# A recommender tower on one core: where the low parts of the one-hot tables are made, and where tile 3's Gram matrices and tile 2's first layer stand on TensorE

## The chip, the cores and the metric

The kernel runs on one core of one Trainium2 chip. The metric is the device time of one execution in microseconds. The profile shows one more execution, whose span is read from the trace. The metric counts somewhat more than the span does.

## What is computed

A batch of 512 samples is worked through. Each sample has 26 ids, one into each of 26 tables of 128-wide float32 rows, and one dense row of 128 features. The 27 vectors of a sample are multiplied with one another (a 27 by 27 Gram matrix), the 351 products above its diagonal stand beside the dense row and a second copy of it, and three layers follow.

```
e = jnp.stack([tbl_0[ids[:, 0]], ..., tbl_25[ids[:, 25]]], axis=1)
combined = jnp.concatenate([dense[:, None, :], e], axis=1)
interactions = jnp.einsum('bnd,bmd->bnm', combined, combined)[:, triu_i, triu_j]
h = jnp.concatenate([dense, interactions, dense], axis=1)
h = jnp.maximum(h @ W_top1 + b_top1, 0.0)
h = jnp.maximum(h @ W_top2 + b_top2, 0.0)
y = h @ W_top3
```

## The kernel before

**Two ways to a row.** Twelve tables of 1000 rows are "hot": they are read whole, and their rows are picked by a matrix product with a one-hot matrix. The other 14 ("cold") fields are gathered row by row by GpSimd's indirect transfers (line 309), 14 for each of the four tiles of 128 samples, 56 in all, in the order of the tiles. TensorE turns them in groups of four, four, four and two fields (`turn`, line 528).

**The hot tables.** A table has eight chunks of 128 rows. ScalarE rounds it to the matmul's type (`high_part`, lines 450 to 457: table_hi). VectorE subtracts that from the table (`low_part`, line 344: table_lo), in two halves of four chunks each. For each chunk TensorE multiplies both the high and the low part with the one-hot of the chunk (lines 544 and 546, function `hot`). Tables 0 and 1 go one after the other. From then on tables go in pairs (tables 2 and 3 are pair 1, up to tables 10 and 11, pair 5): chunk c of one, chunk c of the other, then chunk c+1. VectorE makes the one-hots of both tables of a pair in one instruction for each of chunks 0 to 6 (line 332), ScalarE that of chunk 7 (line 431). There is one buffer for each chunk, so VectorE makes chunk c of the next pair once TensorE has used chunk c of this one (`hot_used`). Within a pair, VectorE's order is written out in the code: the one-hots of chunks 0 to 3, first half of the low part of the first table, one-hot 4, first half of the second table's, one-hot 5, second half of the first, one-hot 6, second half of the second. A low part waits for the high part of its table (`hi_ready`). TensorE's first matmul of a low part waits for that half (`lo_ready`). A table buffer is loaded anew once its low part is made (SyncE, line 262).

**After the tables.** A list `work` sets the order of TensorE's work, and VectorE and ScalarE walk the same list for the copies that belong to it. In it ("gram", t, k) is a quarter of the Gram matrices of tile t (line 566, 32 products, each of which the trace shows as two matmuls), ("turn", t, j) is the turning of group j of tile t, and ("one", t, o), ("two", t, o) and ("three", t, 0) are the layers, where o is a block of 128 outputs. A "one" is a product with the dense rows (line 577) and three with the pairs (line 593). VectorE copies turned groups (line 386), the odd quarters of the Gram matrices (line 395) and keeps the layers (lines 380 and 376). ScalarE copies the even quarters (line 498).

**The way of the pairs.** Once the four quarters of a tile are copied, SyncE and ScalarE write them to memory (line 231), and when all of it is there they read it back in another layout (line 253). Only then can ("one", t, 0) run its products with the pairs. For the last tile this stands at the end: TensorE runs the dense products of tile 3 (("dense", 3, o)) and layers two and three of tile 2 in that time.

Of the kernel before, what the change touches and what calls it, by code (L numbers as in the profile page):

```python
# [36 lines left out]
def dlrm_tower(nc, ids, hot_ids, dense, hot_tables, tables, w1_in, w2_in, vec_in, scratch, out):  # L37
# [20 lines left out]
    GANGS = 4  # L58
# [20 lines left out]
    lows = [(s, i) for s in (0, 1) for i in range(PARTS[s])]  # L79
    lows += [(2 * p + s, i) for p in range(1, PAIRS) for i in range(2) for s in (0, 1)]  # L80
    low_at = {u: n + 1 for n, u in enumerate(lows)}

    SPLITS = 4

# [8 lines left out]
    with ExitStack() as ctx:  # L93
# [3 lines left out]
        def ps(name, shape, dt):  # L97
            return ctx.enter_context(nc.psum_tensor(name, shape, dt))
# [27 lines left out]
        gram = [ps(f"gram{i}", [P, 4 * P], F32) for i in range(GANGS)]  # L126
# [37 lines left out]
        def one(t):  # L164
            return [("one", t, o) for o in range(O1)]

        def rest(t):
            return [("two", t, 0), ("two", t, 1), ("three", t, 0)]

        work = []  # L170
        for k in range(GANGS):
            work += [("pick", None, 2 * k), ("pick", None, 2 * k + 1), ("gram", 0, k)]
        for k in range(GANGS):
            work += [("gram", 1, k), ("turn", 2, k)]
        for k in range(GANGS):
            work += [("gram", 2, k), ("one", 0, k)]
        work += [("two", 0, 0), ("two", 0, 1), ("turn", 3, 0), ("three", 0, 0)] + one(1)
        work += [("turn", 3, 1), ("two", 1, 0), ("two", 1, 1), ("one", 2, 0), ("one", 2, 1), ("turn", 3, 2), ("three", 1, 0),
                 ("turn", 3, 3)]
        work += [("gram", 3, 0), ("one", 2, 2), ("gram", 3, 1), ("gram", 3, 2), ("one", 2, 3), ("gram", 3, 3)]  # L180
        work += [("dense", T - 1, o) for o in range(O1)] + rest(2) + one(3) + rest(3)
        layers = [u for u in work if u[0] in ("one", "two", "three")]
        acc_number = {u: n for n, u in enumerate(layers)}
# [24 lines left out]
        def group_number(t, j):  # L208
            return NG * t + j
# [47 lines left out]
        @block.sync  # L257
        def _(sp):
            def load_table(s):
                if s >= TABLES:  # L260

                    sp.wait_ge(lo_ready, low_at[s - TABLES, PARTS[s - TABLES] - 1])
                sp.dma_start(table[:, s % TABLES, :, :],
                             hot_tables[:, s * C:(s + 1) * C, :]).then_inc(table_landed[s], 16)

            sp.dma_start(ids_i[:], ids.rearrange("(p t) f -> p t f", t=T)).then_inc(ids_landed, 16)
            half = C // HALVES
            sp.dma_start(table[:, 0, 0:half, :], hot_tables[:, 0:half, :]).then_inc(half_landed, 16)
            sp.dma_start(table[:, 0, half:C, :], hot_tables[:, half:C, :]).then_inc(table_landed[0], 16)
            load_hot_ids(sp, 1)  # L270
            for s in range(1, S):
                if s >= AHEAD:

                    sp.wait_ge(table_landed[s - AHEAD], 16)
                load_table(s)
                if s == 2:
                    load_hot_ids(sp, 2)
                if s == 3:
                    load_hot_ids(sp, 3)
                if s == 5:  # L280
                    sp.dma_start(dense_t[:], dense).then_inc(dense_landed, 16)
            sp.dma_start(w1[:], w1_in).then_inc(w1_landed, 16)
            sp.dma_start(w2[:], w2_in).then_inc(rest_landed, 16)
            sp.dma_start(vec[:], vec_in).then_inc(rest_landed, 16)

            for t in range(T):
                write(sp, t, (0, 1))
                repack(sp, t, (0, 1) if t == T - 1 else range(REPACKS))

            sp.wait_ge(acc_kept, len(layers))  # L290
            sp.dma_start(out.rearrange("(a b) o -> a (b o)", a=1),
                         y[:].rearrange("a p t -> a (p t)")).then_inc(out_written, 16)
            sp.wait_ge(out_written, 16)
# [20 lines left out]
        @block.vector  # L314
        def _(dve):
            dve.wait_ge(iota_ready, 1)
            nc.vector.tensor_copy(row_of[:], row_of_i[:]).then_inc(rows_ready, 1)
            dve.wait_ge(rows_ready, 1)

            def ids_there(s):  # L320

                if s in (0, *IDS_FIRST):
                    dve.wait_ge(hot_ids_landed[(0, *IDS_FIRST).index(s)], 16)

            def one_hot_made(s, c):
                nc.vector.tensor_scalar(one_hot[:, c, s % 2, :], ids_bc[:, s, :], row_of[:, c:c + 1], None,  # L326
                                        ALU.is_equal).then_inc(hot_dve, 1)

            def one_hots_made(p, c):

                dve.wait_ge(hot_used, max(used_at[2 * p - 2, c, None], used_at[2 * p - 1, c, None]))
                nc.vector.tensor_scalar(one_hot[:, c, :, :], ids_bc[:, 2 * p:2 * p + 2, :], row_of[:, c:c + 1], None,  # L332
                                        ALU.is_equal).then_inc(hot_dve, 1)

            def low_part(s, i):
                if s == 0:
                    dve.wait_ge(hi_ready, i * HALVES // PARTS[0] + 1)
                elif i == 0:
                    dve.wait_ge(hi_ready, s + HALVES)
                    if s >= SPLITS:  # L340

                        dve.wait_ge(hot_used, used_at[s - SPLITS, C - 1, None])
                cs = slice(i * C // PARTS[s], (i + 1) * C // PARTS[s])
                nc.vector.tensor_tensor(table_lo[:, s % SPLITS, cs, :], table[:, s % TABLES, cs, :],  # L344
                                        table_hi[:, s % SPLITS, cs, :], ALU.subtract).then_inc(lo_ready, 1)

            ids_there(0)
            for c in range(3):
                one_hot_made(0, c)
            for i in range(PARTS[0]):  # L350
                low_part(0, i)
            for c in range(3, C - 1):
                one_hot_made(0, c)
            ids_there(1)
            for c in range(C - 1):
                one_hot_made(1, c)
                if c in (1, 4):
                    low_part(1, c // 4)
            for p in range(1, PAIRS):
                ids_there(2 * p)  # L360
                for c in range(C - 1):
                    one_hots_made(p, c)
                    if c >= 3:
                        low_part(2 * p + (c - 3) % 2, (c - 3) // 2)

            dve.wait_ge(w1_landed, 16)
            nc.vector.tensor_tensor(w1[:, 0, :], w1[:, 0, :], w1[:, 1, :], ALU.add).then_inc(w1_ready, 1)

            def layer_kept(kind, t, o):
                n = acc_number[kind, t, o]  # L370
                dve.wait_ge(acc_ready, n + 1)
                if n == 0:

                    dve.wait_ge(rest_landed, 32)
                if kind == "three":
                    last = nc.vector.tensor_copy(y[0:1, :, t].rearrange("a (g s) -> a s g", s=4),
                                                 layer_bank(kind, t, o)[0:1, :].rearrange("a (s g) -> a s g", s=4))
                else:
                    to, bias = (h1, o) if kind == "one" else (h2, O1 + o)
                    last = nc.vector.tensor_scalar(to[:, t % 2, o, :], layer_bank(kind, t, o), vec[:, bias:bias + 1], 0.0,  # L380
                                                   ALU.add, ALU.max)
                last.then_inc(acc_kept, 1)

            def group_kept(t, j):
                dve.wait_ge(group_turned, group_number(t, j) + 1)
                nc.vector.tensor_copy(slots(t, 1 + S + 4 * j, len(groups[j])),
                                      group_bank(t, j)[:, 0:len(groups[j]), :].rearrange("d n (g s) -> d n g s", s=Q)).then_inc(group_kept_dve, 1)

            def pairs_moved(t, k):
                g = GANGS * t + k  # L390
                dve.wait_ge(gram_ready, g + 1)
                if k == 1 and t >= 2:

                    dve.wait_ge(written[t - 2], 16 * Q)
                nc.vector.tensor_copy(gram_place(g), gram_bank(g)).then_inc(moved_dve, 1)  # L395

            for kind, t, i in work:
                if kind == "turn":
                    group_kept(t, i)
                elif kind == "gram":  # L400
                    if i % 2:
                        pairs_moved(t, i)
                elif kind in ("one", "two", "three"):
                    layer_kept(kind, t, i)
# [291 lines left out]
```

## Time and profile before

| | us |
|---|---|
| median of three timed runs | 120.61 |
| the three runs | 121.64, 118.88, 120.61 |
| the profiled execution | 118.26 |
| its span in the trace | 116.4 |
| mean granted clock of TensorE over the span | 0.971 |
| TensorE busy with matmuls | 104.2 (90%) |
| TensorE busy with weight loads | 89.5 (77%) |
| VectorE busy | 63.5 (55%) |
| GpSimd busy | 61.8 (53%) |
| ScalarE busy | 40.1 (34%) |

The span is shorter than the profiled execution's own time by 1.9 us, which lie around it. TensorE is busy for most of the span. The question for each edit is where TensorE waits, and whether the work ahead of the last transfers gets shorter. A granted clock of 1.00 is 2.4 GHz, 0.50 is 1.2 GHz.

### The profile page before, as it was taken

Reading aid. Unit: us, or ns where it says so; the run is one execution under the profiler, and the core shown is the slowest. Engines: PE = TensorE matmul, PEld = TensorE weight load, DVE = VectorE, ACT = ScalarE, POOL = GpSimd, SP = SyncE. Lnnn points to the kernel's source line nnn. Section 1 sums busy time; section 2 is a strip of 40 time slices with the busy share of each in tenths; the row PEclk is TensorE's granted clock in tenths of the full one; section 3 lists DMA queues with packets and bytes.
Section 4 is the critical chain, followed back from the end, with each engine's and each line's share of the span. In section 5 each row is a group of like instructions: output and inputs, shape, how many; then the busy total and the mean of one; then the engine's idle time right before and its main releaser. Section 6 shows DMA issues by size and latency. Waiting matters only on the chain.

```text
span 116.4 us, 3492 instructions
## 1 busy us (share of the span) xinstructions
PE 104.2 (90%) x1536; PEld 89.5 (77%) x1536; DVE 63.5 (55%) x121; ACT 40.1 (34%) x63; POOL 61.8 (53%) x63
## 2 busy tenths in 40 slices
PE   5999938999999999999999958799999989981992
PEld 5957716888888888899999846789899878951990
DVE  0299999898899998990010425122545532230232
ACT  5089929716929929846203100100000011000000
POOL 2388987777877768777777777777200000000000
PEclk9999997799999999999999999999999999999599
DMA  2999997844826991121221535642620000053000
GB/s 38 287 371 400 394 394 221 301 162 117 304 77 165 428 350 55 45 51 45 68 51 51 194 76 131 205 108 51 197 65 2 0 6 6 0 158 62 0 0 1
DMA packets 8241, 16.41 MB, mean 141 GB/s; under 512 B 4257, under 2 KB 4513, under 8 KB 7970
## 3 DMA queue, kind: packets, MB, share of 16 engines
q1 hardware_dynamic: 5776, 11.48, 29.2%
q0 software_dynamic: 1792, 3.67, 11.1%
q10 hardware_dynamic: 658, 1.03, 2.8%
q8 instruction: 12, 0.20, 0.7%
q14 instruction: 3, 0.02, 0.1%
HBM read 14.41 MB, written 1.77 MB: 139 GB/s over the span
## 4 chain that ended last, share of the span: by engine, by line
PE 73%; DVE 13%; DMA 8%; issue 2%; ACTq 1%; ACT 1%; SPq 0%
PE gram L566 15%; PE acc L546 9%; PE turned L544 8%; PE acc L544 8%; PE turned L546 8%; PE acc L593 7%; PE acc L604 5%; DMA table<-in_hot 4%; DVE one_hot L326 4%; PE acc L577 3%; DVE table_lo L344 3%; DVE one_hot L332 3%; PE turned L528 3%; PE gram L528 3%; PE turned L593 2%
## 5 line engine op out<-in xcount | busy, mean ns | idle before, releaser
L309 POOL DMA_INDIRECT rows<-in_tbl,ids_i x56 | 61.0, 1089 | 19.8 <-issue 16.8
L332 DVE TENSOR_SCALAR one_hot<-ids_bc,row_of 128x1024 fp32r<-128x1024 int16 x35 | 26.1, 757 | 2.0 <-PE turned L546 1.2
L544 PE MATMUL turned<-one_hot,table_hi 128*128 128x512 f32 (+1 forms) x64 | 23.7, 378 | 0.3 <-ACT table_hi L455 0.3
L546 PE MATMUL turned<-one_hot,table_lo 128*128 128x512 f32 (+1 forms) x64 | 23.0, 367 | 0.0
L566 PE MATMUL gram<-vecs_t 128*27 128x27 f32 x1024 | 18.2, 226 | 3.1 <-issue 1.9
L566 PEld LDWEIGHTS gram<-vecs_t 128*27 128x27 f32 x1024 | 16.1, 150 | 5.7 <-issue 2.9
L546 PE MATMUL acc<-one_hot,table_lo 128*128 128x512 f32 (+1 forms) x48 | 17.6, 380 | 2.3 <-DVE table_lo L344 2.3
L544 PE MATMUL acc<-one_hot,table_hi 128*128 128x512 f32 (+1 forms) x48 | 17.8, 384 | 0.0
L380 DVE TENSOR_SCALAR h<-acc,vec 128x128 f32<-128x128 f32 x20 | 7.0, 351 | 19.1 <-PE acc L593 13.9
L344 DVE TENSOR_TENSOR table_lo<-table,table_hi 128x512 fp32r<-128x512 f32 (+1 forms) x26 | 16.4, 639 | 0.1
L498 ACT ACTIVATE gram_s<-gram 128x216 f32<-128x216 f32 x8 | 2.8, 351 | 39.3 <-PE gram L566 39.3
L544 PEld LDWEIGHTS turned<-one_hot,table_hi 128*128 128x128 f32 x64 | 12.0, 188 | 3.1 <-DVE one_hot L326 0.6
L546 PEld LDWEIGHTS turned<-one_hot,table_lo 128*128 128x128 f32 x64 | 12.1, 189 | 2.1 <-DVE table_lo L344 0.5
L546 PEld LDWEIGHTS acc<-one_hot,table_lo 128*128 128x128 f32 x48 | 9.7, 201 | 4.4 <-DVE table_lo L344 3.2
L450 ACT ACTIVATE table_hi<-table 128x1024 fp32r<-128x1024 f32 x11 | 11.3, 1053 | 2.8 <-DMA table<-in_hot 2.8
L395 DVE COPY gram_s<-gram 128x216 f32<-128x216 f32 x8 | 3.1, 382 | 14.7 <-PE gram L566 14.7
L544 PEld LDWEIGHTS acc<-one_hot,table_hi 128*128 128x128 f32 x48 | 9.7, 201 | 1.3
L593 PE MATMUL acc<-pairs,w 117*128 117x128 f32 x72 | 10.0, 275 | 0.0
L593 PEld LDWEIGHTS acc<-pairs,w 117*128 117x128 f32 x72 | 9.0, 192 | 0.0
L442 ACT ACTIVATE vecs_t<-gram 128x512 f32<-128x512 f32 (+1 forms) x8 | 4.4, 548 | 11.0 <-PE gram L528 11.0
L604 PE MATMUL acc<-h,w 128*128 128x128 f32 x64 | 7.9, 276 | 0.0
L326 DVE TENSOR_SCALAR one_hot<-ids_bc,row_of 128x512 fp32r<-128x512 int16 x14 | 5.9, 477 | 3.5 <-DMA ids_bc<-in_hot_ids 3.5
(41 smaller groups left out, 90.7 us busy)
## 6 DMA issues: line engine op xcount, KB each, us to landing
table<-in_hot SPq DMA_DIRECT2D x11, 512.0 KB, 6.0
w<-in_W_top SPq DMA_DIRECT2D x1, 1280.0 KB, 7.2
ids_bc<-in_hot_ids SPq DMA_DIRECT2D x1, 1024.0 KB, 8.6
rows<-in_tbl,ids_i POOLq DMA_INDIRECT x56, 3.6
scratch<-gram_s SPq DMA_DIRECT2D x8, 108.0 KB, 2.1
scratch<-gram_s ACTq DMA_DIRECT2D x8, 108.0 KB, 2.4
pairs<-scratch SPq DMA_DIRECT2D x4, 156.0 KB
table<-in_hot SPq DMA_DIRECT2D x2, 256.0 KB, 4.5
```

The costliest lines, as they stand in the source:

```text
L309: pool.indirect_dma_start(rows[:, t % RINGS, COLD.index(f), :], None, tables[f], bass.IndirectOffsetOnAxis(ap=ids_i[:, t, f:f + 1].bitcast ...
L326: nc.vector.tensor_scalar(one_hot[:, c, s % 2, :], ids_bc[:, s, :], row_of[:, c:c + 1], None, ALU.is_equal).then_inc(hot_dve, 1)
L332: nc.vector.tensor_scalar(one_hot[:, c, :, :], ids_bc[:, 2 * p:2 * p + 2, :], row_of[:, c:c + 1], None, ALU.is_equal).then_inc(hot_dve, 1)
L344: nc.vector.tensor_tensor(table_lo[:, s % SPLITS, cs, :], table[:, s % TABLES, cs, :], table_hi[:, s % SPLITS, cs, :], ALU.subtract).then_ ...
L380: last = nc.vector.tensor_scalar(to[:, t % 2, o, :], layer_bank(kind, t, o), vec[:, bias:bias + 1], 0.0, ALU.add, ALU.max)
L450: nc.scalar.activation(table_hi[:, s % SPLITS, :, :], table[:, s % TABLES, :, :], ACT.Copy).then_inc(hi_ready, 1)
L528: last = nc.tensor.transpose(group_bank(t, j)[:, i, :], rows[:, t % RINGS, COLD.index(f), :], ident[:])
L544: nc.tensor.matmul(hot_bank(s, h), table_hi[:, s % SPLITS, c, :], picked, start=(c == 0), stop=False)
L546: nc.tensor.matmul(hot_bank(s, h), table_lo[:, s % SPLITS, c, :], picked, start=False, stop=(c == C - 1)).then_inc(hot_used, 1)
L566: last = nc.tensor.matmul(gram[k][G * s:G * s + N, i * N:i * N + N], one, one, start=True, stop=True)
L593: last = nc.tensor.matmul(bank, w1[0:R, 2 + c, oc], pairs[:, t % 2, :, c * G:c * G + G], start=False, stop=(c == 2))
L604: last = nc.tensor.matmul(bank, w2[:, c, oc], h1[:, t % 2, c, :], start=(c == 0), stop=(c == O1 - 1))
```

## The change

Two orders are written in another way. In the loop over pairs, VectorE makes the low parts behind the one-hots of chunks 0, 1, 3 and 4 instead of 3, 4, 5 and 6. The order among the four is the same.

In the list `work`, the quarters of tile 2 and the first layer of tile 0 are interleaved in another way; turns 2 and 3 of tile 3 are moved ahead of ("two", 1, 1); the third layer of tile 1 stands behind the first quarter of tile 3; and the four blocks of ("one", 2, ·), two of which stood before tile 3's Gram matrices and two between their quarters, now stand two between the quarters and two behind the last.

```diff
+
+    LOW_BEHIND = (0, 1, 3, 4)
...
-        for k in range(GANGS):
-            work += [("gram", 2, k), ("one", 0, k)]
+        work += [("gram", 2, 0), ("gram", 2, 1), ("one", 0, 0), ("gram", 2, 2), ("one", 0, 1), ("gram", 2, 3), ("one", 0, 2),
+                 ("one", 0, 3)]
         work += [("two", 0, 0), ("two", 0, 1), ("turn", 3, 0), ("three", 0, 0)] + one(1)
-        work += [("turn", 3, 1), ("two", 1, 0), ("two", 1, 1), ("one", 2, 0), ("one", 2, 1), ("turn", 3, 2), ("three", 1, 0),
-                 ("turn", 3, 3)]
-        work += [("gram", 3, 0), ("one", 2, 2), ("gram", 3, 1), ("gram", 3, 2), ("one", 2, 3), ("gram", 3, 3)]
+        work += [("turn", 3, 1), ("two", 1, 0), ("turn", 3, 2), ("turn", 3, 3), ("two", 1, 1)]
+        work += [("gram", 3, 0), ("three", 1, 0), ("gram", 3, 1), ("one", 2, 0), ("gram", 3, 2), ("one", 2, 1), ("gram", 3, 3)]
+        work += [("one", 2, 2), ("one", 2, 3)]
         work += [("dense", T - 1, o) for o in range(O1)] + rest(2) + one(3) + rest(3)
...
                 for c in range(C - 1):
                     one_hots_made(p, c)
-                    if c >= 3:
-                        low_part(2 * p + (c - 3) % 2, (c - 3) // 2)
+                    if c in LOW_BEHIND:
+                        n = LOW_BEHIND.index(c)
+                        low_part(2 * p + n % 2, n // 2)
```

VectorE, pair 1, in the order of its instructions. Before:

```order
L332 TENSOR_SCALAR one_hot<-ids_bc,row_of 128x1024 x4
L344 TENSOR_TENSOR table_lo<-table,table_hi 128x512
L332 TENSOR_SCALAR one_hot<-ids_bc,row_of 128x1024
L344 TENSOR_TENSOR table_lo<-table,table_hi 128x512
L332 TENSOR_SCALAR one_hot<-ids_bc,row_of 128x1024
L344 TENSOR_TENSOR table_lo<-table,table_hi 128x512
L332 TENSOR_SCALAR one_hot<-ids_bc,row_of 128x1024
L344 TENSOR_TENSOR table_lo<-table,table_hi 128x512
```

The same pair on VectorE with the change (lines are two further down):

```order
L334 TENSOR_SCALAR one_hot<-ids_bc,row_of 128x1024
L346 TENSOR_TENSOR table_lo<-table,table_hi 128x512
L334 TENSOR_SCALAR one_hot<-ids_bc,row_of 128x1024
L346 TENSOR_TENSOR table_lo<-table,table_hi 128x512
L334 TENSOR_SCALAR one_hot<-ids_bc,row_of 128x1024 x2
L346 TENSOR_TENSOR table_lo<-table,table_hi 128x512
L334 TENSOR_SCALAR one_hot<-ids_bc,row_of 128x1024
L346 TENSOR_TENSOR table_lo<-table,table_hi 128x512
```

The first low part has three one-hots fewer ahead of it, and the same instructions remain: seven one-hots and four low parts in a pair.

TensorE, from the turning of group 2 of tile 3 (the first row) to the dense products of tile 3 (the last). Before, with the two "one" blocks of tile 2 that stood ahead of it:

```order
L577 MATMUL acc<-dense_t,w 128x128
L593 MATMUL acc<-pairs,w 128x128 x3
L528 MATMUL turned<-ident,rows 128x128 x4
L610 MATMUL acc<-h,vec 1x128 x2
L528 MATMUL turned<-ident,rows 128x128 x2
L566 MATMUL gram<-vecs_t 27x27 x32
L577 MATMUL acc<-dense_t,w 128x128
L593 MATMUL acc<-pairs,w 128x128 x3
L566 MATMUL gram<-vecs_t 27x27 x64
L577 MATMUL acc<-dense_t,w 128x128
L593 MATMUL acc<-pairs,w 128x128 x3
L566 MATMUL gram<-vecs_t 27x27 x32
```

With the change, from the six turned fields of groups 2 and 3 on (lines are three further down):

```order
L531 MATMUL turned<-ident,rows 128x128 x6
L607 MATMUL acc<-h,w 128x128 x4
L569 MATMUL gram<-vecs_t 27x27 x32
L613 MATMUL acc<-h,vec 1x128 x2
L569 MATMUL gram<-vecs_t 27x27 x32
L580 MATMUL acc<-dense_t,w 128x128
L596 MATMUL acc<-pairs,w 128x128 x3
L569 MATMUL gram<-vecs_t 27x27 x32
L580 MATMUL acc<-dense_t,w 128x128
L596 MATMUL acc<-pairs,w 128x128 x3
L569 MATMUL gram<-vecs_t 27x27 x32
L580 MATMUL acc<-dense_t,w 128x128
```

Ahead of the last quarter stand two "one" blocks of tile 2 where there were four, and half of layer two of tile 1 stands between the last turned group and the first quarter.

## Rows read from the trace of the kernel before

**Rows 1.** The page, TensorE's granted clock in 40 slices of the span.

```profile
PEclk9999997799999999999999999999999999999599
```

**Rows 2.** Windows: us, then each engine's busy time, PEclk, DMA share, GB/s.

```profile
14.45:18.68 4.23, 1.95 (x7) 0.97 (x6) 4.23 (x8) 1.95 (x3) 3.58 (x3) 0.99 0.99 381
18.68:22.08 3.40, 3.40 (x10) 2.68 (x8) 3.40 (x6) 3.40 (x8) 2.53 (x3) 0.51 0.69 198
...
104.30:107.26 2.96, 0.11 (x2) 0.00 (x0) 0.36 (x1) 0.00 (x0) 0.00 (x0) 1.00 0.32 66
107.26:109.90 2.64, 2.64 (x12) 2.64 (x13) 0.35 (x1) 0.00 (x0) 0.00 (x0) 0.52 0.00 0
```

**Rows 3.** Timeline of TensorE (start, us), pair 1's waits, starts of pairs 2, 4, 5.

```profile
16.60 0.49 PE L546 MATMUL acc<-one_hot,table_lo 128*128 128x512 f32 x1 [1.75 <-DVE table_lo L344]
...
17.87 0.50 PE L546 MATMUL acc<-one_hot,table_lo 128*128 128x512 f32 x1 [0.53 <-DVE table_lo L344]
...
26.99 0.48 PE L544 MATMUL turned<-one_hot,table_hi 128*128 128x512 f32 x1
...
42.73 0.48 PE L544 MATMUL turned<-one_hot,table_hi 128*128 128x512 f32 x1
...
50.94 0.37 PE L544 MATMUL acc<-one_hot,table_hi 128*128 128x256 f32 x1
```

**Rows 4.** The chain that ended last, VectorE in pair 1: start, us.

```profile
13.30 2.65 DVE one_hot L332 x4
15.95 0.60 DVE table_lo L344
```

**Rows 5.** Timeline of VectorE, where the one-hots of pair 2 begin.

```profile
20.27 2.07 DVE L332 TENSOR_SCALAR one_hot<-ids_bc,row_of 128x1024 fp32r<-128x1024 int16 x3
```

**Rows 6.** Timeline of ScalarE: high part of table 3, and of tables 10 and 11.

```profile
12.31 1.05 ACT L450 ACTIVATE table_hi<-table 128x1024 fp32r<-128x1024 f32 x1
...
43.51 2.00 ACT L450 ACTIVATE table_hi<-table 128x1024 fp32r<-128x1024 f32 x2
```

**Rows 7.** Timeline of TensorE, a Gram quarter of tile 1, broken off.

```profile
69.23 0.31 PE L566 MATMUL gram<-vecs_t 128*27 128x27 f32 x8 [1.30 <-issue]
```

**Rows 8.** Timeline of TensorE, layers of tile 2 and quarters of tile 3.

```profile
90.31 0.39 PE L577 MATMUL acc<-dense_t,w 128*128 128x128 f32 x2
...
92.09 0.60 PE L528 MATMUL turned<-ident,rows 128*128 128x128 f32 x4
...
93.15 0.44 PE L528 MATMUL turned<-ident,rows 128*128 128x128 f32 x2
94.11 1.08 PE L566 MATMUL gram<-vecs_t 128*27 128x27 f32 x64 [0.52 <-DVE vecs_t L386]
```

**Rows 9.** Timeline of VectorE between turn 2 and quarter 0 of tile 3.

```profile
93.34 0.35 DVE L376 COPY y<-acc 1x128 f32<-1x128 f32 x1
93.63 0.42 DVE L386 COPY vecs_t<-turned 128x256 f32<-128x256 f32 x1
```

**Rows 10.** The chain again: a "one" at full clock, then the end.

```profile
90.69 0.67 PE acc L593 x6
...
101.62 2.48 DMA scratch<-gram_s
...
104.80 2.42 DMA pairs<-scratch
...
111.83 1.84 PE acc L604 x16
```

**Rows 11.** Timeline of TensorE, its last work ahead of the last transfer.

```profile
103.52 0.89 PE L610 MATMUL acc<-h,vec 128*1 128x128 f32 x4
```

**Rows 12.** The last gather: timeline of GpSimd, and its time to landing.

```profile
81.28 0.94 POOL L309 DMA_INDIRECT rows<-in_tbl,ids_i  x1 [0.30 <-issue]
...
DMA to landing us min/median/max: 3.2/3.2/3.2
```

## The prediction

> **What bounds the kernel now.** I read the page's slices first. TensorE's granted clock stands at its full level nearly everywhere and dips in two places: in slices 7 and 8, and in the third slice from the end [rows 1]. The windows put numbers on them. From 18.68 to 22.08 the clock is 0.51, which is the 1.2 GHz level. In the stretch before, 14.45 to 18.68, TensorE was busy for 1.95 of 4.23 us [rows 2]. Near the end it worked for 0.11 of 2.96 us and then started at 0.52 [rows 2]. So TensorE sets the pace, and it loses time where it waits and again where it restarts at half clock. The timeline names the first waits: 1.75 and 0.53 us for VectorE's low parts, both in pair 1, which begins at 14.45 [rows 3]. The chain of waits names the second: the writing and reading back of tile 3's pairs, ending at 107.22 [rows 10].
>
> **Low parts, pair 1.** Pair 1 lasts from 14.45 to 26.99, which is 12.54 us. Pair 4, which like pair 1 has two turned groups in it, lasts from 42.73 to 50.94, 8.21 us [rows 3]. The excess is 4.33 us: 2.28 of waits, about 1.6 of half clock (3.40 us for eight matmuls that take half of it elsewhere, rows 2) and the rest restarts.
> With the change VectorE begins the pair at 13.30 as before. A one-hot takes 2.65/4 = 0.66 and a low part 0.60 [rows 4]. The first low part is done at 13.30 + 0.66 + 0.60 = 14.56 instead of 16.55. TensorE wants it after one matmul of 0.23 (8.21 us for 32 matmuls and two turns), at 14.68: no wait. The second low part is done at 14.56 + 1.26 = 15.82. Its high part is there at 13.36 [rows 6], so VectorE does not stall on it. TensorE wants it at 14.45 + 3 x 0.23 = 15.14 and waits 0.7 where it waited 2.28 in all. Later one-hots come at 16.5, 17.1, 18.3, 19.6 and 20.3, while TensorE, 0.92 us to a chunk, asks for chunk 2 at 17.0 and for chunk 6 at about 21.1: no wait. TensorE is then busy for over four fifths of the stretch in which it was busy for under half, and I take it that the clock stays up. The excess that is left is 0.7 and a restart of 0.2. Saved: 4.33 - 0.9 = 3.4 us. Bounds: 4.3 if nothing is left of the excess, and 0 if something else holds pair 1.
> The clock rests on a judgement. The Trainium skill, "TensorE: Matmul & The Clock Gate", Part 1, says that the gate halves the clock after an idle stretch and gives it back after sustained work. This trace is harsher than "idle": the clock fell with no gap over 1.75 us. By the page the short gap that is left costs nothing, as in my sum. By the row I can't exclude it, which is a rival below.
>
> **Pairs 2 to 5.** Nothing is added here: VectorE has 7 x 0.66 + 4 x 0.60 = 7.0 us of work in a pair (before, its last part ends as the next pair begins at 20.27 [rows 5]) against TensorE's 7.9 to 8.2, so it keeps its lead when TensorE moves 3.4 us forward. What is new is that a low part may come up for work before its high part is there, and VectorE is in order, so six one-hots stand behind it. The tightest place is pair 5. VectorE gets there at 20.3 + 3 x 7.05 = 41.4 and wants the high part of table 10 at 42.1. ScalarE had it at 43.51 + 1.0 = 44.5 [rows 6] and follows TensorE, so 41.1 now. One us of room, and even a stall would first eat VectorE's lead over TensorE (pair 5 starts at 47.5). Cost: nothing.
>
> **Tile 2's quarters.** The same blocks in another order; two quarters now stand side by side. I take zero. In the rows a quarter can break off with nothing to wait for: 1.30 us of "issue" with eight matmuls left [rows 7]. So the bound is 1.3 us lost, and as much gained if that wait goes.
> The Trainium skill, "Runtime: NRT & Kernel Launch", Instruction fetch mechanics, says that the fetching of instructions in blocks is mostly hidden behind issue. By it the order costs nothing. The trace has this one wait that it does not cover.
>
> **Turns 2 and 3 of tile 3.** Before, turn 2 begins at 92.09 and quarter 0 at 94.11, with 0.52 of waiting for VectorE's copy of turn 3 [rows 8]. VectorE copies turn 2, then y, then turn 3, and y takes 93.63 - 93.34 = 0.29 of it [rows 9]. Now y is behind, so the copies end 0.3 earlier, and half of a layer two covers them on TensorE instead of a layer three. That half is no new work. I take 0.4 of the 0.52. Bounds 0 and 0.5. The third layer is now between quarters 0 and 1, with its input kept during quarter 0.
>
> **Layer one of tile 2.** Two blocks took 92.09 - 90.31 = 1.78 us ahead of tile 3's quarters [rows 8]. Now two blocks stand between the quarters as before, and the other two come behind the last. This is 1.78 us off TensorE's way to the last quarter, and so off the start of the last transfers. The transfers themselves are unchanged: 101.62 + 2.48 for the writing, 104.80 + 2.42 for the reading [rows 10]. TensorE ended at 103.52 + 0.89 = 104.4 [rows 11] and idled until 107.26, which is 2.85 us. The two blocks fill 1.8 of that, so 1.05 stays idle and nothing is late. Saved: 1.8, and I see no way for it to be less than 1.5.
>
> **The clock after the last transfer.** From 107.26 to 111.83 TensorE runs four blocks of six matmuls [rows 2, 10]. One at full clock takes 0.67 [rows 10], four 2.7. The half clock costs 4.57 - 2.7 = 1.9. With one us idle in place of 2.85 I expect full clock. Saved: 1.9. Bounds 0 and 1.9.
>
> **Sum.** 3.4 + 0 + 0.4 + 1.8 + 1.9 = 7.5 us. The profiled execution took 118.26 (span 116.4, and 1.9 around it), so it would take 110.8. The timed median of 120.61 is 2.35 above the profiled one, with a spread of 118.88 to 121.64. I take the 7.5 off the median: 113.1.
>
> **The rivals.**
> *The clock still falls in one place.* For it: it fell with 1.95 of 4.23 us busy [rows 2], and both places keep a gap (0.7 and 1.05). Against it: both gaps are a third of the old ones or a little more. It gives back 1.6 to 1.9: 114.9.
> *The hot tables give nothing.* Pair 1 could be held by something that comes due once VectorE is early, such as a table that lands later in other executions. Then only the end of the kernel gains: 120.61 - 4.1 = 116.5. Against it: the high part of table 3 has 1.1 us of room before its low part begins.
> *The gathers take over.* GpSimd works through 56 gathers at its own pace. The last is issued at 81.28 and lands 3.2 later, at 84.5 [rows 12]. Turn 3 and its copy took 94.11 - 93.15 = 0.96 [rows 8], so quarter 0 can't start before 85.4. By my sum it starts at 94.11 - 3.4 - 1.8 - 0.5 - 0.4 = 88.0, where 0.5 is the third layer that went behind it. There are 2.6 us of room. Were the gathers 4 us later in the slower timed executions, the gain would shrink by 1.4 to 2: 115.
> *Slower.* VectorE stuck on `hi_ready`: low part s waits for ScalarE with six one-hots behind it, and ScalarE waits for TensorE's turned groups before it makes the next high parts. This starts to cost once a high part is later than VectorE by more than VectorE's lead on TensorE, about 6 us at pair 5 (41.4 against 47.5), and it must then cost four pairs 2.5 us each to outweigh 7.5 and reach 123. The row that comes closest has a high part ready 1 us ahead [rows 6].
>
> **How the numbers follow.** Forecast 0.60, clock 0.18, hot tables 0.11, gathers 0.07, slower 0.02, and 0.02 for sums of rivals that end near no change. About 2% is what a measurement here can tell from none. Under 118.2 lie the forecast, the clock case, the gathers and most of the hot-table case: faster 0.93. Within 2%: 0.05. Slower: 0.02. The range reaches down to 110.2: the whole excess of pair 1 (0.9 more), the issue wait gone (1.3) and a little of what the slower executions lose beyond the profiled one. Upward it takes in the clock, gather and hot-table cases: 117.0.
>
> **What would show it.** Right: in pair 1 a single wait of about 0.7 us for a low part; granted clock 1.0 from 18 to 23 us; pair 2 starting near 23.6; quarter 0 of tile 3 starting near 88 with little wait; about 1 us idle before the last blocks, and these in 2.7 us; a span near 109. Wrong: a clock of 0.5 in either place, VectorE waiting for table_hi in pairs 2 to 5, TensorE waiting for gathered rows, or new issue waits in tile 2's quarters.

## The result and the profile after

The changed kernel takes 111.37 us (median of four, 110.64 to 113.16), the kernel before 119.75 us in the same comparison (118.88 to 121.64). The ratio is 0.931 with a 95% interval of 0.918 to 0.944. Forecast were 113.1 us with a range of 110.2 to 117.0, from a median of 120.61. Here and below a median takes every timed execution, while a ratio leaves out those more than 1.5% above their kernel's fastest, so the two need not agree. The profiled execution of the changed kernel took 112.03 us with a span of 110.2, 6.2 less than that of before.

The timeline of TensorE after the change, in pair 1 and at the start of pairs 2 and 5 (columns as in rows 3):

```profile
15.21 0.39 PE L547 MATMUL acc<-one_hot,table_hi 128*128 128x512 f32 x1
...
16.63 0.50 PE L549 MATMUL acc<-one_hot,table_lo 128*128 128x512 f32 x1 [0.54 <-DVE table_lo L346]
...
24.21 0.48 PE L547 MATMUL turned<-one_hot,table_hi 128*128 128x512 f32 x1
...
48.15 0.36 PE L547 MATMUL acc<-one_hot,table_hi 128*128 128x256 f32 x1
```

Of the waits of 1.75 and 0.53 us [rows 3], one of 0.54 is left. Pair 1 lasts 24.21 - 15.21 = 9.00 us where it lasted 12.54. It begins 0.76 later, because the first transfer of table 0 ended 0.72 later in this execution (6.28 us where it was 5.56). That accounts for pair 5 starting 2.79 us earlier (48.15 against 50.94) and not 3.5. The windows show the clock in the same stretches as rows 2. The first busy time is TensorE's, the share with two decimals is its granted clock:

```profile
15.21:19.44 4.23, 3.69 (x16) 2.63 (x15) 4.23 (x8) 1.91 (x2) 3.31 (x4) 1.00 0.94 353
19.44:22.84 3.40, 3.40 (x18) 2.79 (x18) 3.40 (x6) 3.40 (x8) 2.65 (x3) 1.00 0.87 274
67.50:70.90 3.40, 2.90 (x78) 2.06 (x74) 1.50 (x3) 0.35 (x1) 2.48 (x4) 0.55 0.21 59
...
102.66:105.30 2.64, 2.64 (x23) 2.64 (x24) 1.02 (x3) 0.00 (x0) 0.00 (x0) 1.00 0.00 0
```

In pair 1 and at the end it is full: 23 matmuls in the last 2.64 us window where there were 12. But it fell in a new place, near 67. The timeline shows what stands ahead of that and behind it, in the Gram quarters of tiles 1 and 2. The word "issue" marks idle time behind which the profile shows nothing that was waited for:

```profile
62.41 0.60 PE L531 MATMUL turned<-ident,rows 128*128 128x128 f32 x4 [0.36 <-issue]
...
64.53 0.99 PE L569 MATMUL gram<-vecs_t 128*27 128x27 f32 x56
67.33 0.33 PE L569 MATMUL gram<-vecs_t 128*27 128x27 f32 x8 [1.81 <-issue]
...
74.12 0.75 PE L569 MATMUL gram<-vecs_t 128*27 128x27 f32 x40
75.64 0.53 PE L569 MATMUL gram<-vecs_t 128*27 128x27 f32 x24 [0.76 <-issue]
```

TensorE stopped for 1.81 us in the middle of a quarter, at the same matmul as in rows 7 (eight are left), with nothing to wait for. It then ran at 1.2 GHz. Tile 1's first quarter starts at 60.74, still 2.8 us earlier than before (63.52), tile 2's first at 70.92, only 1.1 us earlier (72.03). So 1.7 us of the gain was lost between 60.7 and 70.9 us. The issue waits there sum to 2.2 us where they were 1.3, and the rest, about 0.8, is the half clock. The work in that stretch is the same in both kernels: this loss is not the price of the new order, which only begins at tile 2's second quarter. The end of the kernel, from the last quarter of tile 3 on, by the chain of waits:

```profile
95.25 1.06 PE gram L569 x52
...
97.17 2.50 DMA scratch<-gram_s
...
100.36 2.26 DMA pairs<-scratch
...
102.66 1.60 PE turned L596 x12
104.27 1.34 PE gram L596 x12
105.61 1.84 PE acc L607 x16
```

The transfers take what they took [rows 10], they start 4.5 us earlier, and the four blocks behind them take 105.61 - 102.66 = 2.95 us in place of 4.57. TensorE idled for 0.92 us ahead of them. Quarter 0 of tile 3 starts at 89.68, with no row of waiting, where it started at 94.11 behind a wait of 0.52.

### The profile page after: what moved, and what is told of

Same layout as the page of the kernel before. It is cut to its first block, busy times and chain, and to the rows that moved or that the text cites. A ratio compares the mean times of both kernels' runs of the same rounds, so it can differ in the third digit from the quotient of the medians.

```text
span 110.2 us, 3492 instructions
## 1 busy us (share of the span) xinstructions
PE 101.0 (92%) x1536; PEld 87.3 (79%) x1536; DVE 62.8 (57%) x121; ACT 40.0 (36%) x63; POOL 57.0 (52%) x63
## 4 chain that ended last, share of the span: by engine, by line
PE 74%; DVE 10%; DMA 9%; issue 3%; ACTq 1%; ACT 1%; SPq 0%
PE gram L569 15%; PE turned L547 9%; PE acc L549 8%; PE turned L549 8%; PE acc L547 8%; PE acc L596 6%; PE acc L607 5%; DMA table<-in_hot 5%; PE turned L531 4%; DVE one_hot L328 4%; DVE table_lo L346 4%; PE acc L580 3%; PE gram L531 3%; DMA scratch<-gram_s 2%; DMA pairs<-scratch 2%
## 5 line engine op out<-in xcount | busy, mean ns | idle before, releaser
L311 POOL DMA_INDIRECT rows<-in_tbl,ids_i x56 | 56.2, 1004 | 19.9 <-issue 16.8
L334 DVE TENSOR_SCALAR one_hot<-ids_bc,row_of 128x1024 fp32r<-128x1024 int16 x35 | 25.5, 760 | 0.0
L549 PE MATMUL acc<-one_hot,table_lo 128*128 128x512 f32 (+1 forms) x48 | 16.6, 359 | 0.5 <-DVE table_lo L346 0.5
L547 PE MATMUL acc<-one_hot,table_hi 128*128 128x512 f32 (+1 forms) x48 | 16.9, 364 | 0.0
L549 PEld LDWEIGHTS acc<-one_hot,table_lo 128*128 128x128 f32 x48 | 9.1, 189 | 2.3 <-DVE table_lo L346 1.2
L547 PEld LDWEIGHTS acc<-one_hot,table_hi 128*128 128x128 f32 x48 | 9.1, 189 | 1.2
L389 DVE COPY vecs_t<-turned 128x512 f32<-128x512 f32 (+1 forms) x8 | 4.9, 623 | 5.4 <-PE turned L531 4.9
```

Source lines behind the costliest of these rows:

```text
L311: pool.indirect_dma_start(rows[:, t % RINGS, COLD.index(f), :], None, tables[f], bass.IndirectOffsetOnAxis(ap=ids_i[:, t, f:f + 1].bitcast ...
L547: nc.tensor.matmul(hot_bank(s, h), table_hi[:, s % SPLITS, c, :], picked, start=(c == 0), stop=False)
L549: nc.tensor.matmul(hot_bank(s, h), table_lo[:, s % SPLITS, c, :], picked, start=False, stop=(c == C - 1)).then_inc(hot_used, 1)
```

## The experiments

Times below are medians, beside those of the kernel before on the same chip. The ratios have an interval of 1 to 1.8% to either side, so the traces decide more than the times do.

### One half of the change at a time

`e1_low_only` has the new low parts with the old work list, `e2_work_only` the new work list with the old low parts (the diff above, cut in two).

> The low parts behind one-hots 0, 1, 3 and 4, the work list as before. Theory: pair 1 lasts 9.1 us instead of 12.5, clock 1.0 from 18 to 23 us, and all of it reaches the end: 3.4 us less than before, about 116.3 against a median of 119.75. The end of the kernel is as before: 2.85 us idle, then half clock. Rival (what is won early is lost later, to gathers or to waits of VectorE on table_hi): less than 1.5 us.

> The work list of the change, the low parts as before. Theory: 4.1 us less than before (1.8 for two blocks, 0.4 for the gap ahead of quarter 0 of tile 3, 1.9 for the clock at the end), about 115.7. Pair 1 keeps its waits of 1.75 and 0.5 us and its half clock. Rival (clock still falls after a gap of 1 us): 2.2 us less, 117.6.

Measured: before 119.02 us; e1 115.89 (ratio 0.982, 0.964 to 1.000), 3.1 us less; e2 114.24 (0.977, 0.965 to 0.989), 4.8 us less. The parts add up to 7.9 us, and the whole change on another chip, `e0_change_again`, gives 118.86 - 110.84 = 8.0. By the medians neither half hides the other. The ratios say less: the halves save 1.8% and 2.3% by them, e1's interval reaches no change at all, and the whole change saves 5.4 to 6.9% on three chips. So the times alone don't show that the halves add up to the whole, and the traces have to. In e1's trace pair 1 lasts 8.98 us (14.50 to 23.48) with a single wait of 0.53. Pair 5 starts 32.92 us after pair 1, against 36.49 before. So the theory holds, and the rival, that what is won early is lost later, falls for the hot tables. At the end TensorE idled for 3.17 us and went on at half clock, as before. The clock fell in one more place in this trace, in the Gram quarters at 71.5 us. From 67.50 to 71.48, ahead of that, TensorE was busy for 2.65 of 3.98 us, and its longest wait was 0.65 us. In e2's trace pair 1 has its waits of 1.74 and 0.53 and lasts 12.50 us, and the last four blocks start after 0.87 us of idling, and their first 25 matmuls take 2.78 us, as in the change's trace, where the kernel before needed 4.41.

> The changed kernel once more, as the one that the next three are compared with. About 111.4 us, 0.93 of before. In executions whose granted clock is 1.0 throughout it should take about 111, with one fall of the clock about 112.5.

Measured: 110.84 us. Three executions took 110.79 to 110.89 at a granted clock of 1.000. The fourth took 112.60 at 0.999, so what it lost was not a fall of the clock, and no trace shows what it was.

### Only two blocks moved

```diff
-        work += [("turn", 3, 1), ("two", 1, 0), ("two", 1, 1), ("one", 2, 0), ("one", 2, 1), ("turn", 3, 2), ("three", 1, 0),
-                 ("turn", 3, 3)]
-        work += [("gram", 3, 0), ("one", 2, 2), ("gram", 3, 1), ("gram", 3, 2), ("one", 2, 3), ("gram", 3, 3)]
+        work += [("turn", 3, 1), ("two", 1, 0), ("two", 1, 1), ("turn", 3, 2), ("three", 1, 0), ("turn", 3, 3)]
+        work += [("gram", 3, 0), ("one", 2, 0), ("gram", 3, 1), ("gram", 3, 2), ("one", 2, 1), ("gram", 3, 3)]
+        work += [("one", 2, 2), ("one", 2, 3)]
```

> The kernel before with one thing changed: two of the four blocks of (one, 2) stand behind the last quarter of tile 3. Theory: 1.8 for the blocks and 1.9 for the clock, 3.7 us less than before, about 116.1; about 1 us idle ahead of the last blocks. If tile 2's order and the turned groups carry more than 0.4, this falls behind e2 by that much.

Measured: 114.98 us against 119.02, 4.0 less. The idle time ahead of the last blocks is 1.07 us and they run at full clock. The wait ahead of tile 3's quarter 0 is still there, 0.51 us, where e2 has none. So by the medians 4.0 of the 4.8 us that the work list gives come from these two blocks. The rest of the list is worth the 0.5 us of that wait in the trace; e3 falls behind e2 by 0.7, which this measurement can't tell from it.

### The clock at the end by itself

Nothing is moved; TensorE gets matmuls to do while it waits for tile 3's pairs.

```diff
                 elif kind in ("one", "two", "three"):
                     layer(kind, t, i)
+                    if (kind, t) == ("three", T - 2):
+                        pe.wait_ge(moved_act, GANGS // 2 * T)
+                        for _ in range(10):
+                            nc.tensor.matmul(gram[2][:, 0:P], ident[:], ident[:], start=True, stop=True)
```

> The kernel before with ten more matmuls of 0.22 us on TensorE after the last layer of tile 2, into a bank that nobody reads afterwards, in the 2.85 us in which it idled. No work is moved. Theory: the idle gap shrinks to about 0.7 us, the clock stays at 1.0 and the last four blocks take 2.7 us instead of 4.6: 1.9 us less than before, about 117.9. Rival (the last blocks are slow for another reason, such as pairs that are read right after they land): no gain.

Measured: 117.26 us against 119.02, 1.8 less, from work that computes nothing. Windows of its trace, pair 1 first, then a stretch of the Gram quarters, then the last blocks:

```profile
15.26:19.49 4.23, 1.92 (x8) 0.97 (x6) 4.23 (x8) 2.12 (x3) 3.28 (x4) 1.00 1.02 383
19.49:23.00 3.51, 3.51 (x19) 2.91 (x18) 3.51 (x6) 3.51 (x7) 2.63 (x3) 1.00 0.77 219
71.00:75.00 4.00, 3.07 (x72) 2.54 (x73) 0.76 (x2) 0.35 (x1) 3.09 (x4) 0.50 0.65 174
75.00:78.00 3.00, 3.00 (x74) 2.72 (x74) 0.73 (x2) 0.00 (x0) 2.09 (x4) 0.53 0.44 106
...
108.63:111.41 2.78, 2.78 (x25) 2.78 (x25) 1.05 (x3) 0.00 (x0) 0.00 (x0) 1.00 0.00 0
```

Two things are to be seen. The last blocks' first 25 matmuls take 2.78 us where the kernel before needed 4.41 for them, behind a wait of 0.95 us where it had 2.85. They still start as soon as the pairs land, so the slow restart was the clock's and not the data's. The 1.8 us between the medians fit this, but single executions of the two kernels overlap (115.08 to 118.02 against 116.29 to 120.56), so the price is read from the traces: 1.6 us. And pair 1 has the same idling as before (1.92 of 4.23 us busy, where rows 2 have 1.95), yet the clock stayed at 1.00 behind it. Pair 1 lasted 10.99 us, not 12.54. Whether the clock falls behind such a stretch differs from one execution to the next. The same trace has half clock in the Gram stretch, from 71.0 to 77.8 us, behind an issue wait of 1.69 us that ended at 69.1.

### How much later the low parts may come

```diff
-    LOW_BEHIND = (0, 1, 3, 4)
+    LOW_BEHIND = (2, 3, 4, 5)
```

> The change with the low parts behind one-hots 2, 3, 4 and 5. Theory (TensorE waits for low parts because VectorE makes one-hots first that are not due yet, 0.66 us each): the first low part is two one-hots later than in the change, so TensorE waits about 1.1 and 0.5 us in pair 1 instead of one wait of 0.5; 1.1 us more than the change while the clock stays up, 2.7 where it falls. Rival (only the fall of the clock costs, not the wait): as the change.

Measured: 113.60 us against 110.84 of the change on the same chip. The timeline of TensorE in pair 1:

```profile
16.17 0.50 PE L549 MATMUL acc<-one_hot,table_lo 128*128 128x512 f32 x1 [1.10 <-DVE table_lo L346]
17.50 0.50 PE L549 MATMUL acc<-one_hot,table_lo 128*128 128x512 f32 x1 [0.59 <-DVE table_lo L346]
```

Pair 1 lasts 10.35 us at full clock, 1.4 more than the change's 8.96, and the two profiled executions differ by the same 1.4 (112.17 and 110.79). The two waits are 1.2 us longer than the change's one, and they are paid in full without any fall of the clock. The rival, that only the clock costs, falls. The medians differ by 2.8; two of e5's four executions have a granted clock of 0.985 (113.98 and 114.34 us) where none of the change's four is below 0.999.

### The issue waits

`e8_adjacent` puts tile 2's four quarters side by side, `e9_spread` spreads them over the layers of tile 0.

```diff
-        work += [("gram", 2, 0), ("gram", 2, 1), ("one", 0, 0), ("gram", 2, 2), ("one", 0, 1), ("gram", 2, 3), ("one", 0, 2),
-                 ("one", 0, 3)]
+        work += [("gram", 2, k) for k in range(GANGS)] + one(0)
```

and for e9 in place of the same two lines that e8 takes out and the one behind them:

```diff
+        work += [("gram", 2, 0), ("one", 0, 0), ("gram", 2, 1), ("one", 0, 1), ("one", 0, 2), ("gram", 2, 2), ("one", 0, 3)]
+        work += [("two", 0, 0), ("two", 0, 1), ("gram", 2, 3), ("turn", 3, 0), ("three", 0, 0)] + one(1)
```

> The change with all four quarters of tile 2 side by side and the four blocks of the first layer of tile 0 behind them. Same work. Theory (instructions come to TensorE in blocks at a limited rate, and quarters use them up fastest, 64 matmuls and 64 weight loads in 1.05 us): waits named issue grow by 1 us or more in tiles 1 and 2, and so does the time. Rival (order is free there): issue waits of 2 to 3 us as in the change, same time.

> The change with the quarters of tile 2 spread over the first and second layer of tile 0 (one or two blocks, then both halves of layer two, between them). Same work, and tile 2's pairs still come back before they are wanted near 92. Theory (instruction supply): issue waits of tile 2 shrink to near nothing, 0.5 to 1 us less than the change, about 110.6. Rival: same time.

Measured: 111.99 us for e8, 110.35 for e9, beside 110.84 for the change. TensorE's waits named issue in Gram quarters sum to 3.8, 1.3 and 2.3 us in the three traces. Timeline of TensorE, e8:

```profile
68.93 3.17 PE L568 MATMUL gram<-vecs_t 128*27 128x27 f32 x176 [0.66 <-DVE vecs_t L388]
74.68 1.33 PE L568 MATMUL gram<-vecs_t 128*27 128x27 f32 x80 [2.59 <-issue]
```

And the change again (`e0_change_again`), in the same place:

```profile
68.26 0.89 PE L569 MATMUL gram<-vecs_t 128*27 128x27 f32 x48 [0.52 <-DVE vecs_t L389]
69.49 1.53 PE L569 MATMUL gram<-vecs_t 128*27 128x27 f32 x80 [0.35 <-issue]
70.95 0.49 PE L580 MATMUL acc<-dense_t,w 128*128 128x128 f32 x2
71.28 0.83 PE L596 MATMUL acc<-pairs,w 117*128 117x128 f32 x6
72.04 0.75 PE L569 MATMUL gram<-vecs_t 128*27 128x27 f32 x40
74.04 0.53 PE L569 MATMUL gram<-vecs_t 128*27 128x27 f32 x24 [1.24 <-issue]
```

The breaks stand at a fixed distance. From the first break in tile 2 here (48 matmuls done) to the second, TensorE runs 80 + 2 + 6 + 40 = 128 matmuls, each with a weight load, which is 256 instructions. In e8 it comes after 176 - 48 = 128 matmuls too, but all of them in quarters, used up in about 2.3 us, and the wait is 2.59. Counted over the whole kernel, the breaks of over 0.2 us in the quarters of tiles 1 and 2 stand at one of the same three matmuls in all thirteen traces (724, 850 and 978 of 1536, counted from 0), whatever the order of the work. And the page of every kernel has a DMA queue of instructions:

```profile
q8 instruction: 12, 0.20, 0.7%
```

Twelve packets for 1536 matmuls and 1536 weight loads are 256 instructions each. In e8's trace one of these packets moves from 72.28 to 73.25 us, inside the wait of 2.59 us, and TensorE goes on at 74.68. In all traces together there are 32 issue waits of over 0.2 us behind the hot tables, and every one ends 1.2 to 1.6 us after such a packet did. So TensorE waits for its next block of instructions. The Trainium skill, "Runtime: NRT & Kernel Launch", Instruction fetch mechanics, states that engines fetch their program in blocks of 256 instructions, which agrees, and that this is mostly hidden, which does not hold here: 64 matmuls with 64 loads in 1.05 us use a block up in 2.1 us, and the waits are up to 2.6 us. Where two breaks follow at the shortest distance, TensorE goes on 4.0 to 4.9 us after it last did, in 15 cases. So in this stretch a block would have to last four to five microseconds for nothing to be lost. The times of e8 and e9 lie on the two sides that the supply theory gives, but e8's executions (111.29 to 114.05) overlap with the change's (110.79 to 112.60). The difference between e9 and the change, 0.5 us, is not clear from four executions each either, so both ran again, with one version more.

### The version that beats both

`e11_spread_again` is e9. `e10_spread_both` is e9 with tiles 0 and 1 evened out as well:

```diff
-        for k in range(GANGS):
-            work += [("pick", None, 2 * k), ("pick", None, 2 * k + 1), ("gram", 0, k)]
-        for k in range(GANGS):
-            work += [("gram", 1, k), ("turn", 2, k)]
+        work += [("pick", None, 0)]
+        for k in range(GANGS):
+            work += [("pick", None, k + 1), ("gram", 0, k)]
+        work += [("pick", None, 5), ("pick", None, 6), ("gram", 1, 0), ("pick", None, 7), ("gram", 1, 1), ("turn", 2, 0)]
+        work += [("gram", 1, 2), ("turn", 2, 1), ("turn", 2, 2), ("gram", 1, 3), ("turn", 2, 3)]
```

> The changed kernel, the one that the next two are compared with on this chip: 110.8 to 111.4 us. Where its clock falls once in the Gram stretch, 1.5 us more.

> The order of e9 with more rounds. Theory (instruction supply): 0.5 us less than the changed kernel, since about 1 us of issue waits in tile 2's quarters goes; fewer executions with a fall of the clock, since the longest gap there shrinks. Rival: no difference beyond 0.2 us.

> The order of e9 with the quarters of tiles 0 and 1 also evened out: one pick of the last tables between two quarters, and tile 2's turns from the second quarter of tile 1 on. Theory: the issue wait of about 1 us in tile 1's third quarter shrinks or goes, up to 1 us less than e9. Rival: the same instructions in the same time only wait elsewhere, and the time is as e9.

| on one chip, six executions each | median us | from, to | issue waits in quarters, us |
|---|---|---|---|
| e12, the change | 110.96 | 110.53, 113.46 | 3.1 |
| e11, tile 2 spread | 109.96 | 109.24, 110.30 | 1.6 |
| e10, all tiles spread | 109.35 | 108.95, 109.91 | 0.5 |

The ranges of e11 and e10 lie wholly below that of the change: they are 1.0 and 1.6 us faster than it by their medians (0.7 and 1.3 us without the change's one execution at a lower clock), and e10 beats both kernels. For e11 0.5 us were forecast. Both differences are below 2%, which is about what two ratios here can tell apart, so they rest on the separate ranges and on the traces. Between e11 and e10 the ranges overlap by half a microsecond. The one issue wait that e10 keeps, on TensorE's timeline:

```profile
65.15 0.30 PE L569 MATMUL gram<-vecs_t 128*27 128x27 f32 x4 [0.48 <-issue]
```

So the rival to e11, no difference, falls. For e10 the trace shows that the wait shrank and did not come back as another issue wait (1.6 to 0.5 us in all); the 0.6 us between the medians fit that, but the overlap leaves it less sure.

## Why the prediction was right, and where its sizes were off

**Pair 1: right.** 3.4 us were forecast, the profile shows 12.54 - 9.00 = 3.54 and e1 alone measures 3.1 by the medians, 2.1 by its ratio. The wait that is left was worked out at 0.7 and is 0.53 in nearly every trace. What I did not see is that the term is made of a sure part and a chance part. Of the excess of 4.33 us, the clock's 1.6 is there only in executions in which the clock falls, as e4's pair 1 of 10.99 us shows. The sure part, from such an execution, is 10.99 - 9.0 = 2.0 us.

**Pairs 2 to 5: right.** VectorE never waits for table_hi in them, and pair 5 starts 32.9 us after pair 1. The rival that the hot tables give nothing, and the slower one (stuck on `hi_ready`), did not come about.

**Tile 2's quarters: the weak step.** I took zero, named 1.3 us as the bound either way, and wrote that the trace has one such wait. It has a second, in tile 2's first quarter, where the order was changed:

```profile
73.54 0.42 PE L566 MATMUL gram<-vecs_t 128*27 128x27 f32 x16 [0.60 <-issue]
```

The term is mis-sized. Over tiles 1 and 2 the traces with the old order have 1.5 to 2.4 us of issue waits in quarters (before, e1, e3, e4), those with the new order 2.1 to 3.1 (the change in three, e2, e5), and these overlap. But most of that is the wait in tile 1's third quarter (0.7 to 1.8 us), ahead of which both orders are the same. In tile 2's quarters alone the old order has 0.60, 0.34, 0.75 and 0.42 us, the new one 0.76, 1.59, 1.46, 1.12 and 1.14. These don't overlap, if only just. By their means the new order costs about 0.7 us of waiting, where e9 and e11 have 0.36 and 0.29 and e8 has 2.59. What the profiled execution lost ahead of 70.9 us is another matter, as said above: a longer wait in tile 1 and the fall of the clock that came with it.

**The gap ahead of tile 3's quarter 0: right.** 0.4 forecast. The wait of 0.52 is gone in the change and in e2, and still 0.51 in e3.

**Two blocks of tile 2: right.** 1.8 forecast. From the start of the writing the end is unchanged but for the clock. Idling shrank from 2.85 to 0.92 us, forecast 1.05. With the clock, e3 measures 4.0 for the forecast 3.7.

**The clock at the end: right, a little too large.** 1.9 forecast, 4.57 - 2.95 = 1.6 in the profile, and 1.6 in the trace of e4, where it is the only thing that changes (1.8 between the medians). I had the slow blocks as 4.57, counted in the chain, against four times a single block.

**The gathers: no part in it, but not at their own pace.** The last was issued at 76.60 instead of 81.28, so the room had even grown. In all nine traces with earlier low parts it was issued at 76.6 to 77.6, in the four with the old ones at 81.28, 80.01, 80.38 and 77.89. The last of these is e4, the one of the four in which the clock did not fall in pair 1. So the gathers are not independent of what the hot tables do, as the rival took them to be. What couples them was not tried.

**The sum.** 7.5 us were forecast; measured are 8.4 between the medians, 8.0 on a second chip and 8.3 on a third, and 6.2 between the two profiled executions. The profiled pair understates it because the one of the change has a fall of the clock in the Gram stretch and a table that landed 0.76 later. Against the second profiled execution of the change, which has no fall (110.79, on another chip), the kernel before's 118.26 is 7.5 more. The forecast of 113.1 is 1.7 too high: 0.9 of it because the kernel before has a median of 119.75 here and not 120.61, the rest because more was saved than forecast. Why the medians differ by another 0.5 to 0.9 is not settled; that some executions of the kernel before have more falls of the clock than the two in its profile (last section) points the same way. The clock rival did occur in some executions of the change (112.03 to 113.46 us), in the one with a trace not in the two places where I looked for it; where it was in the others is not known. About half of the gain is the clock's, and that part hangs on the execution. e4, which moves no work, has one execution at a granted clock of 1.000, of 115.08 us. The change takes 110.5 to 111.6 at that clock on the other chips. So some 4 of the 8 us are won without the clock, where the forecast has 4.0 (1.8 in pair 1, 0.4 and 1.8). The other 3.5 of the forecast took two falls as certain. By its mean clocks the kernel before has one to four of them, so that this half of the sum came out near owes something to chance.

## What to carry over

A wait on TensorE in the middle of dense work cost its own length here every time, and in some executions a half-clock stretch of about 1.5 us on top, so a short wait in the middle of dense work is worth more than the profile of one execution shows. Of the work that doesn't feed the last transfers, as much as fills their time should stand behind their last producer and not ahead of it. Where TensorE runs very many tiny matmuls, spread them among larger ones: the same instructions in a more even order took 1.3 to 1.6 us less here.

## What the runs showed of the hardware

**The clock's falls account for most of the spread of the times.** On the third chip the kernel before ran eleven times. With a mean granted clock over the span of 0.985 it took 116.30 us (one execution), with 0.971 117.83 to 119.35 (six), with 0.956 or 0.957 119.39 to 120.54 (three), with 0.943 120.83 (one). The change, there, took 110.53 to 111.34 with 0.999 or 1.000 (five) and 113.46 with 0.969 (one). e9, e10 and e11 kept 1.000 in all sixteen of their executions, and spread by at most 1.3 us. Not all of the spread is the clock's: on the second chip one execution of the change took 112.60 us at 0.999 where three took 110.8 or 110.9. I had not expected the same idling to be followed by a fall in one execution and not in another, as in e4's pair 1.

**A short wait can be enough for a fall, and a long one need not be.** In e1 the clock fell at 71.5 us, behind 3.98 us in which TensorE was busy for 2.65 and waited 0.65 at the longest. In e3 and e12 it did not fall behind issue waits of 1.61 and 1.59 us.

**TensorE can outrun its own program.** Waits named issue, with no semaphore behind them, stood about 256 instructions apart in runs of tiny matmuls and reached 2.59 us when four quarters stood side by side. Each ended 1.2 to 1.6 us after a packet of instructions had landed. What sets the time between two such packets was not tried.
